# Probabilities transposed three slots behind their scores, and ahead of the product with v, in an attention and FP4 feed-forward kernel

**Trace summary.** One profiled execution on the slowest core, in us unless ns is written; L12 is line 12 of the kernel. 1 busy time (PEld: TensorE's weight loads), 2 busy tenths in 40 slices (PEclk: granted clock), 3 DMA queues, 4 the chain that ended last, 5 costly groups with the idle time before them and its releaser, 6 DMA issues.

```text
span 3783.7 us, 76003 instructions
## 1 busy us (share of the span) xinstructions
PE 3193.0 (84%) x21879; PEld 2598.9 (69%) x21879; DVE 2579.9 (68%) x5148; ACT 1931.0 (51%) x4758; POOL 1755.5 (46%) x1952
## 2 busy tenths in 40 slices
PE   4888888888888888988898888898888888888865
PEld 3666677776777677776677767777677776777654
DVE  4556666776666767677666776767676776666767
ACT  3555555554555455555455555555555555555431
POOL 4444444454445444445444445444444444444531
PEclk8999899999999999999999999999999999999987
DMA  7333332233332333233332333233333233333320
GB/s 238 91 94 105 104 99 76 79 104 95 81 92 78 94 107 79 79 86 92 103 95 78 83 92 101 74 93 91 93 94 82 75 109 91 84 81 87 89 71 17
DMA packets 226651, 345.74 MB, mean 91 GB/s; under 512 B 56720, under 2 KB 101776, under 8 KB 226320
## 3 DMA queue, kind: packets, MB, share of 16 engines
q1 hardware_dynamic: 226320, 342.07, 33.0%
HBM read 112.21 MB, written 25.17 MB: 36 GB/s over the span
## 4 chain that ended last, share of the span: by engine, by line
PE 47%; DVE 27%; issue 12%; POOL 4%; ACT 4%; SPq 3%; DMA 1%; DVEq 1%; ACTq 1%; POOLq 0%
PE ps L756 9%; PE ps L773 8%; PE ps L651 7%; PE ps L653 7%; PE ps L652 7%; DVE nmax L1083 7%; DVE rot L1049 4%; PE ps L740 4%; PE ps L741 4%; POOL arena L1265 2%; DVE fstats L1004 2%; ACT arena L925 2%; DVE h L1014 2%; DVE qtmp L1120 1%; DVE qtmp L1012 1%
## 5 line engine op out<-in xcount | busy, mean ns | idle before, releaser
L1265 POOL TENSOR_SCALAR arena<-arena,rinv 128x128 f32<-128x128 f32 (+7 forms) x1029 | 782.9, 761 | 1759.2 <-DVE rinv L1091 1757.9
L902 ACT ACTIVATE arena<-ps,nmax 128x128 f32<-128x128 f32 (+7 forms) x1029 | 764.6, 743 | 1402.1 <-DVE nmax L1083 1396.7
L1083 DVE TENSOR_REDUCE nmax<-ps 128x1 f32<-128x128 f32 (+7 forms) x1029 | 770.0, 748 | 480.8 <-PE ps L743 473.7
L756 PE MATMUL ps<-identf,arena 128*128 128x128 f32 x4612 | 747.1, 288 | 251.8 <-POOL arena L1265 140.2
L925 ACT COPY arena<-ps 128x512 f32<-128x512 f32 (+3 forms) x1539 | 693.0, 485 | 123.4 <-PE ps L773 92.4
L756 PEld LDWEIGHTS ps<-identf,arena 128*128 128x128 f32 x4612 | 508.7, 144 | 355.0 <-issue 165.7
L740 PE MATMUL ps<-kh,qs 128*128 128x384 f32 (+5 forms) x1541 | 569.6, 371 | 105.5 <-ACT v L878 70.1
L773 PE MATMUL ps<-arena,v 128*64 128x256 f32 (+1 forms) x5120 | 559.1, 365 | 0.0
L741 PE MATMUL ps<-kl,qs 128*128 128x384 f32 (+5 forms) x1541 | 540.5, 352 | 0.0
L773 PEld LDWEIGHTS ps<-arena,v 128*64 128x64 f32 x5120 | 346.8, 137 | 167.4 <-issue 3.0
L1251 POOL TENSOR_TENSOR rot<-rot 128x512 f32<-128x512 f32 x263 | 358.1, 1362 | 91.3 <-DVE rot L1049 91.3
(11 more groups left out here) (222 smaller groups left out, 6225.1 us busy)
## 6 DMA issues: line engine op xcount, KB each, us to landing
qs<-rot SPq DMA_DIRECT2D x1040, 64.0 KB, 2.0
kh<-rot SPq DMA_DIRECT2D x1040, 64.0 KB, 2.0
kl<-rot SPq DMA_DIRECT2D x1040, 64.0 KB, 2.0
w_in<-win_split SPq DMA_DIRECT2D x65, 512.0 KB, 3.7
w_v<-wv_split SPq DMA_DIRECT2D x33, 512.0 KB, 3.3
w_out<-wout_split SPq DMA_DIRECT2D x33, 512.0 KB, 3.8
resid<-in_x SPq DMA_DIRECT2D x9, 1024.0 KB, 5.4
mid<-resid SPq DMA_DIRECT2D x32, 256.0 KB, 2.3
```

Source lines behind the costliest of these rows:

```text
L756: mm = pe.transpose(ps[:, 4 + tg % 2, j * P:(j + 1) * P], prob(u, (j0 + j) * P, P), identf[:, :])
L902: act.activation(prob(u, 0, w).rearrange("p (c k) -> p c k", k=chunk), src, ACT.Exp, bias=nmax[:, u % STATS:u % STATS + 1], scale=1.0, acc ...
L1083: dve.tensor_reduce(nmax[:, u % STATS:u % STATS + 1], ps[:, b0:b0 + w // chunk, 0:chunk], axis=AX.XY, op=ALU.max, negate=True).then_inc(ma ...
L1265: pool.tensor_scalar(pr, pr, rinv[:, u % STATS:u % STATS + 1], 1.0, ALU.mult, ALU.mult).then_inc(prob_ok, 1)
```

**Old kernel.**

| | before |
|---|---|
| median of 3 runs | 3791.27 us (3786.3 to 3795.46) |
| the profiled execution's own time | 3785.51 us |
| its span | 3783.7 us |
| TensorE matmuls (PE) busy | 3193.0 us, 84% |
| TensorE weight loads (PEld) busy | 2598.9 us, 69% |
| VectorE (DVE) busy | 2579.9 us, 68% |
| ScalarE (ACT) busy | 1931.0 us, 51% |
| GpSimd (POOL) busy | 1755.5 us, 46% |
| granted TensorE clock, mean | 0.940 of full speed |
| chain that ended last | PE 47%, DVE 27%, issue 12%, POOL 4%, ACT 4% |

**Task.**

```python
x = x + attn(layernorm(x))      # 16 heads of width 64, rotary embedding, causal softmax
x = x + ffn(layernorm(x))       # FP4 quantised, inner width 704

# attn, for each batch row and head
att = einsum('bhqd,bhkd->bhqk', q, k) * scale
att = where(mask, att, -inf)
att = softmax(att, axis=-1)
y   = einsum('bhqk,bhkd->bhqd', att, v)
out = y @ W_out.T + b_out

# ffn, q() being the FP4 quantise and dequantise in blocks of 16
h   = silu(q(x) @ q(w_gate).T) * (q(x) @ q(w_up).T)
out = q(h) @ q(w_down).T
```

**Change tried.** The distance between a unit's scores and its transposes becomes three slots. TensorE's transposes and ScalarE's copies of them both move by that one constant, as do two waits at the end of the program that are worked out from it. In TensorE's list the transposes come directly behind the slot's scores, and the product with v comes behind them. The slot of the product with v, the number of probability buffers and all other parts stay as they are.

```diff
-LAG = 2
+LAG = 3
 NP_BUF = 3
 PV_SLOT, Y_SLOT = 7, 8
...
-            steps(pe, (scores, pv, transposes, ffn, fill, proj))
+            steps(pe, (scores, transposes, pv, ffn, fill, proj))
```

**Outcome.** Change in run time: +3.1%.

The changed kernel took 3908.74 us (median of 4 runs, 3903.05 to 3910.83) against 3788.78 us for the kernel before on the same chip (median of 4 runs): a ratio of 1.0312, 95% interval 1.0293 to 1.0331. It is slower by 120 us. The kernel before was timed again beside each group of experiments, where its median was 3788.18 and 3791.76 us.

The account below looks back on a forecast made before the run. The prediction took TensorE to bound the kernel by its waits. 120 us removed, less 45 us and 15 us coming back, gave a 60 us gain: 3731 us, 8 times in 10 between 3675 and 3795 us.

Parts of the forecast that it names:

- a third slot removes TensorE's wait for GpSimd's normalisation: Before the transposes of the probabilities: a third slot, 3.7 us, covers nearly all 136 waits, taking away 120 of 140 us.
- 45 us that return at the feed-forward pieces: At the feed-forward transposes: TensorE runs into their waits for VectorE, 72.3 and 45.5 us before; about 45 us return.
- losing the product ahead of the transposes costs about 15 us: In units of two groups: transposes wait for copies behind the newest exponential, without the product ahead; about 15 us more.
- the product itself stays ready: At the product with v: the prediction made no claim about its readiness and gave no size.
- frees ScalarE from its wait for the product: At ScalarE's copies: the 92.4 us wait behind the product with v goes, counted as nothing because off TensorE's path.
- the tied exponential ends no later than the maximum lets it: At the exponential: the transposes it now needs, 0.65 us for four, end about when the maximum does; no cost counted.
- this ring: Between ScalarE and TensorE: tied exponential adds 37 us to 111.2, none of 140 kept, 3828 us; slower overall given 0.18.

**Why the prediction was wrong.**

The main cause of the 120 us is that the product with v no longer fills the time in which TensorE waits for ScalarE's copies. In the kernel before, the product was ready when the scores of its slot ended (the last copy that it reads had ended 1.76 to 5.39 us earlier, as a mean of each product) and ran through that wait. The change takes this away twice over: it puts the product behind the waiting transposes, and the third slot puts the copies that the product reads into the slot just ahead of it, so that in six of the eight product slots they end up to 1.67 us after the scores. Either alone was enough to make the kernel slower. With the new order alone, at the old distance and in six of eight product slots, the kernel took 3870.27 against 3788.18 us. With the longer distance alone, the old order and a fourth buffer of probabilities (the low part of w_down left out to make room), it took 3927.84 us, and moving the products one slot later brought that down to 3787.01 us. From the changed kernel with four buffers, 3877.19 us, the two cures together (the products one slot later, and ahead of the transposes) give back 90 us. The other 32 us are the tie of the exponential to transposes of its own slot, since a fourth buffer took the changed kernel from 3908.74 to 3877.19 us; measured in different groups of runs, the two come to 122 us for 120.

Step by step:

- That a third slot removes TensorE's wait for GpSimd's normalisation: right. It was put at 120 of 140.2 us; the trace after shows 4.1 us left.
- That this is worth time, less 45 us that return at the feed-forward pieces: wrong. TensorE's waits there for VectorE (transposes of the quantised rows, and matmuls behind their split) summed to 168.2 us before (72.3 + 45.5 + 40.8 + 5.5 + 4.1) and to 255.4 us after (31.6 + 47.7 + 74.2 + 54.2 + 47.7): 87 us returned. The two waits that were expected to grow, 72.3 and 45.5 us, fell together from 117.8 to 79.3 us; what grew were the three waits for VectorE's part of the split, from 50.4 to 176.1 us. With a fourth buffer and the products one slot later and ahead of the transposes, the wait for GpSimd was 9.7 us, and the kernel took 3787.01 against 3791.76 us: of 130 us of removed wait, 5 us reached the end. There the feed-forward waits were 236.4 us, 68 more than before, and those of the scores for the copy of v 103.5 us instead of 70.1. With 9 us more of the transposes' wait for ScalarE's copies and a new wait of 16 us at the product, 126 us came back elsewhere. The Trainium skill (Perfetto Trace Analysis, Optimization Strategies) advises to optimise the engines that block the critical path when TensorE idles. The trace agrees only in part: GpSimd was 4% of the chain that ended last, and with TensorE's wait for it almost gone the kernel gained those 5 us, as other waits took its place.
- That losing the product ahead of the transposes costs about 15 us: the mechanism was right, its size was not. The new order alone, at the old distance, cost 82 us; with a ready product and a distance of three slots, standing behind the transposes cost 63 us. In the changed kernel the transposes' wait for ScalarE's copies rose by 107 us, from 111.2 to 218.0.
- That the product itself stays ready: never asked, and the step that was missing. The prediction moved the copies by a slot and saw that this frees ScalarE from its wait for the product (92.4 us before; 41.9 of it stayed), but left out the other direction, the product's own need of those copies, though its slot stayed where it was. The Trainium skill (Trainium Architecture — The Big Picture, Inside one NeuronCore) says that engines run in parallel from instruction streams of their own and meet only through semaphores. The trace agrees: with the product back ahead of the transposes, TensorE stood 221.9 us (206.3 us with four buffers) at the product's wait, with the transposes behind it in its list.
- That the tied exponential ends no later than the maximum lets it: wrong in the sum, by 32 us. Its wait for the transposes is 237.7 us in the changed kernel, as those transposes wait for ScalarE's copies themselves. The prediction had named this ring as the strongest way to a slower time, but at 37 us and with the wait for GpSimd unchanged. It exists, and is the smaller part. With the product ahead of those transposes it costs far more: 4058.47 us with three buffers, 3927.84 us with four.

What stays open: four buffers at the old distance, with the low part of w_down left out, were not measured, nor the products one slot later with three. The later products moved their bias add, projections and part of the layer norm along, so the 3787.01 us is not the price of one wait alone. That the freed 136 us turned into the feed-forward's waits is read from the totals, not tested by itself. These waits do go with the distance and not with the order: they sum to 168.2 us before and 163.7 us with the new order alone, and to 236.4 to 259.3 us in all six kernels with three slots.

**What to carry to other kernels.**

When a stage of a software pipeline is moved by a slot, list both its producers and its consumers: a consumer left in its slot loses a slot of slack, here from a product ready 1.76 us or more ahead to one that was late by up to 1.67 us. Ready work ahead of a waiting instruction can hide that wait; here, putting it behind cost 82 us by itself. Before moving such work, read from the timeline how long the instruction behind it would have waited without it. And count a removed wait as gain only after asking where the engine stops next: here 136 us of wait for one engine were followed by 87 us of new wait for another.

**What the runs showed of the hardware.**

Nothing unexpected: TensorE's busy time (3193.0 us before, 3209.3 us after) and its mean granted clock (0.940 and 0.936) hardly moved, and what changed was where the engines waited.
